# One of three threshold counts moved to ScalarE, as a sum of signs, in 11 of 15 search steps

**Trace summary.** One profiled execution on the slowest core, in us unless ns is written; L12 is line 12 of the kernel. 1 busy time (PEld: TensorE's weight loads), 2 busy tenths in 40 slices (PEclk: granted clock), 3 DMA queues, 4 the chain that ended last, 5 costly groups with the idle time before them and its releaser, 6 DMA issues. The chain is left out here.

```text
span 1782.4 us, 21965 instructions
## 1 busy us (share of the span) xinstructions
PE 1387.3 (78%) x7148; PEld 982.6 (55%) x7148; DVE 1094.5 (61%) x2344; ACT 786.0 (44%) x1509; POOL 916.9 (51%) x685
## 2 busy tenths in 40 slices
PE   3599999999869994866698883787682059999993
PEld 2366666665624452545466562777682037777662
DVE  4889999997359975889233333788886213333231
ACT  0277777776457752326133322354453023333330
POOL 6756767766322221000488871004375727777877
PEclk9879999988979885996799996998896579999997
DMA  7821111111001113940455542011121135554422
GB/s 65 73 45 48 49 40 48 50 36 48 12 1 48 48 48 79 178 69 0 93 99 84 97 63 52 13 47 52 51 72 47 56 82 85 86 82 64 79 44 25
DMA packets 178464, 105.09 MB, mean 59 GB/s; under 512 B 50854, under 2 KB 166851, under 8 KB 178371
## 3 DMA queue, kind: packets, MB, share of 16 engines
q1 hardware_dynamic: 137922, 74.17, 17.2%
q0 software_dynamic: 40448, 29.78, 14.1%
HBM read 58.60 MB, written 48.12 MB: 60 GB/s over the span
## 5 line engine op out<-in xcount | busy, mean ns | idle before, releaser
L2315 POOL DMA_INDIRECT out_dram<-mo_yo,mo_ids x160 | 250.2, 1564 | 94.2 <-issue 53.4
L256 DVE SCALAR_TENSOR_TENSOR cnx_y<-top_hT,tok_cw,cnx_y 128x1012 f32<-128x1012 f32 (+2 forms) x192 | 275.7, 1475 | 6.8 <-ACT cnx_y L337 1.9
L1834 POOL DMA_INDIRECT table<-att_rows,att_sloti x128 | 128.7, 1005 | 221.5 <-DVE att_rows L2047 183.4
L2330 ACT ACTIVATE mo_hs<-mo_psh,mo_b 128x512 f32<-128x512 f32 x160 | 109.9, 687 | 188.1 <-PE mo_psh L2382 188.1
L2382 PE MATMUL mo_psh<-mo_xT,mo_w 128*128 128x512 f32 x320 | 147.2, 603 | 8.9 <-DVE mo_gw L2339 4.4
L1464 POOL DMA_INDIRECT moe_xg<-xrows,top_idx x64 | 62.0, 969 | 173.7 <-POOLq L42 150.6
L2393 PE MATMUL mo_pso<-mo_w,mo_hs 128*128 128x128 f32 x1280 | 149.6, 275 | 1.5 <-DVE mo_yo L2350 1.5
L471 PE MATMUL cnx_psw<-cnx_yn,tok_w 128*128 128x512 f32 x256 | 145.2, 696 | 3.8 <-DVE cnx_yn L266 2.1
L420 POOL TENSOR_TENSOR cnx_w2s<-tok_w,cnx_gs 128x512 f32<-128x512 f32 x64 | 114.1, 1801 | 65.2 <-DVE cnx_gs L279 65.0
L2393 PEld LDWEIGHTS mo_pso<-mo_w,mo_hs 128*128 128x128 f32 x1280 | 146.2, 192 | 2.2 <-DVE mo_yo L2350 1.7
L2346 DVE TENSOR_TENSOR mo_yo<-mo_pso,mo_b 128x512 f32<-128x512 f32 x40 | 27.7, 691 | 185.3 <-DMA out_dram<-mo_yo,mo_ids 152.3
(11 more groups left out here) (399 smaller groups left out, 3026.5 us busy)
## 6 DMA issues: line engine op xcount, KB each, us to landing
cnx_inv<-inv SPq DMA_DIRECT2D x32, 512.0 KB, 3.7
table<-sel_empty SPq DMA_DIRECT2D x8, 1370.0 KB, 24.2
mo_xg<-table SPq DMA_DIRECT2D x40, 274.0 KB, 3.1
moe_w<-L_ffn_w_dram SPq DMA_DIRECT2D x32, 256.0 KB
ybuf<-lru_ho SPq DMA_DIRECT2D x8, 512.0 KB, 3.2
xrows<-lru_x SPq DMA_DIRECT2D x8, 512.0 KB, 3.3
att_h<-ybuf SPq DMA_DIRECT2D x8, 512.0 KB, 5.0
out_dram<-att_h SPq DMA_DIRECT2D x8, 512.0 KB, 3.2
```

The lines of the kernel that those rows point to most:

```text
L256: last = dve.scalar_tensor_tensor(dst[:, :, a:b], src[:, :, a + o:b + o], w["cw"][:, n // NU, t:t + 1], dst[:, :, a:b], ALU.mult, ALU.add)
L1834: pool.indirect_dma_start(table, bass.IndirectOffsetOnAxis(ap=sloti[:, m % 2, q, t:t + 1], axis=0), rows_out[:, m % 2, t, :], None).then_i ...
L2315: pool.indirect_dma_start(out, bass.IndirectOffsetOnAxis(ap=ids[:, i, t:t + 1], axis=0), yo[:, p.u, t, :], None, bounds_check=T - 1, oob_i ...
L2330: act.activation(hs[:, p.u, m, :], psh[:, m, :], ACT.Gelu, bias=b1[:, p.e, m:m + 1])\
```

**Starting point.**

| | before |
|---|---|
| time, median of 3 | 1776.57 us |
| time of the profiled execution | 1784.15 us |
| its span | 1782.4 us |
| VectorE busy in the span | 1094.5 us (61%) |
| ScalarE busy in the span | 786.0 us (44%) |
| TensorE busy in the span | 1387.3 us (78%) |
| the search, from its first count to the end of its last step | 709 to 786 us of the span |
| stretch 709.00 to 785.40: VectorE busy | 67.97 of 76.40 us |
| the same stretch: TensorE busy, granted clock | 60.06 us, 0.94 |
| the same stretch: ScalarE busy | 20.41 us |

**Computes.**

```python
logits = jnp.einsum('gsd,de->gse', xg, gate_w)
probs = jax.nn.softmax(logits, axis=-1)
flat_probs = probs.transpose(2, 0, 1).reshape(En, T)
scores, tok_idx = jax.lax.top_k(flat_probs, cap)     # En = 16, T = 8192, cap = 512
...
shared = jax.nn.gelu(xf @ sw1 + sb1) @ sw2 + sb2
out = (routed + shared).reshape(Bn, Sn, Dn)
```

**Change tried.** In steps 3 to 13 (11 of the 15) VectorE counts two candidates instead of three. For the third it makes an odd integer form of the candidate (`odd`) with one small instruction, ahead of its own counts. ScalarE turns it into a bias (`less`), runs the function Sign over all of `pT` with a sum per partition (`signs`), and turns this sum into a count in column 2 of `cnt`. TensorE's sum over the partitions waits for both engines. On ScalarE, in program order, the instructions of step n stand ahead of the four GELUs of an even step n, and behind those of step n-1 where n is odd.

```diff
+    SIGNED = range(3, STEPS - 1)
+    BIG = 2.0 ** 100
+    NUDGED = BIG * (1.0 + 2.0 ** -23)
...
+            pool.memset(mid[:, :], T / SEG / 2)
             pool.memset(one[:, :], 1.0)
...
             act.wait_ge(s_w, 64)
-            for q in range(PIECES):
-                for m in range(HT):
-                    act.wait_ge(s_hid, HT * q + m + 1)
-                    act.activation(hs[:, m, :], psu[:, m % 2, :], ACT.Gelu_apprx_tanh, bias=b1[:, m:m + 1])\
-                        .then_inc(s_gel, 1)
+            act.wait_ge(s_one, 1)
+
+            def above(n):
+
+                if n in SIGNED:
+                    act.wait_ge(s_odd, n - SIGNED[0] + 1)
+                    act.activation(less[:, :], odd[:, :].bitcast(F32), ACT.Copy, scale=-BIG)
+                    act.drain()
+                    act.activation(junk[:, 2, :], pT[:, :], ACT.Sign, bias=less[:, 0:1], scale=NUDGED, accum_out=signs[:, 0:1])
+                    act.drain()
+                    act.activation(cnt[:, 2:3], signs[:, :], ACT.Identity, bias=mid[:, 0:1], scale=0.5).then_inc(s_sgn, 1)
+
+            for n in range(STEPS):
+                above(n)
+                if n % 2 == 0:
+                    q = n // 2
+                    for m in range(HT):
+                        act.wait_ge(s_hid, HT * q + m + 1)
+                        act.activation(hs[:, m, :], psu[:, m % 2, :], ACT.Gelu_apprx_tanh, bias=b1[:, m:m + 1])\
+                            .then_inc(s_gel, 1)
...
                 now, then = n % 2, (n + 1) % 2
-                for i in range(1, 4):
+                if n in SIGNED:
+                    dve.tensor_scalar(odd[:, :], cand[:, now, 3:4], 1, None, ALU.bitwise_or).then_inc(s_odd, 1)
+                for i in range(1, 3 if n in SIGNED else 4):
                     last = dve.tensor_scalar(junk[:, i - 1, :], pT[:, :], cand[:, now, i:i + 1].bitcast(F32), None, ALU.is_ge,
                                              ALU.add, accum_out=cnt[:, i - 1:i])
                 last.then_inc(s_cnt, 1)
...
                 pe.wait_ge(s_cnt, n + 1)
+                if n in SIGNED:
+                    pe.wait_ge(s_sgn, n - SIGNED[0] + 1)
                 pe.matmul(psc[:, 0:3], k["same"][:, :], cnt[:, 0:3], start=True, stop=True).then_inc(s_sum, 1)
```

More of the change, by code:

```diff
@@ L1117, in select_tokens @@
         junk = s.sb("junk", [P, 3, T // SEG], BF16)
+        odd = s.sb("odd", [P, 1], I32)
+        less, signs, mid = s.sb("less", [P, 1]), s.sb("signs", [P, 1]), s.sb("mid", [P, 1])
         gt = s.sb("gt", [P, T // SEG])
@@ L1150, in select_tokens @@
         s_oh, s_ob, s_ov, s_li = s.sem2("oh"), s.sem2("ob"), s.sem2("ov"), s.sem2("li")
+        s_odd, s_sgn = s.sem("odd"), s.sem("sgn")
         s_end, s_mine, s_moved = s.sem("end"), s.sem("mine"), s.sem("moved")
```

**Effect.** Slower: a run takes 0.76% more time than it did.

The changed kernel took 1794.42 us (median of 5 runs, 1790.45 to 1797.86), the kernel before 1776.79 us in the same series (5 runs, 1775.15 to 1786.81). The ratio is 1.0076 with a 95% interval from 1.0050 to 1.0103: slower by 9 to 18 us. The forecast was 1783.4 us, at most 1788.5.

What follows compares the result with a forecast made beforehand. VectorE was taken to bound a serial 15-step search. Odd steps losing 10.8 us less 4.0 us gained in even steps made it 6.8 us slower: 1783.4 us, range 1779.5 to 1788.5 us.

Steps and rivals of the forecast that it cites:

- The direction and its reason: Whole kernel: slower by over 0.2%, chance 0.86, as odd-step signs on in-order ScalarE start only behind the GELUs.
- The size of the odd steps: Search steps 3 to 13, six odd: TensorE's sum starts 1.8 us later than before, 10.8 us lost.
- The even steps: Search steps 4 to 12, five even: ScalarE's 2.0 us hide behind VectorE's counts; about 0.8 us each, 4.0 us gained.
- table loads: ScalarE, each change between GELU and Sign: taken as needing none; if needed, much slower than the sum; no separate chance.

**Why the prediction was wrong.**

The change moves one of three threshold counts from VectorE to ScalarE in 11 of 15 serial search steps. It made the kernel slower, ratio 1.0076 (1.0050 to 1.0103), 1794.42 us where 1783.4 had been forecast. The main cause is that in odd steps ScalarE gets to the signs only after four GELUs of the step before: in the trace these six steps took 39.98 us instead of 30.41. A second cause comes out of the first. TensorE then stands idle for 2.63 us, and in four of the six cases its clock falls to 1.2 GHz (a granted clock of 0.50) for most of the products that follow. With two products whose results are not used put into each of those waits, and nothing else changed, the search lost 4.4 us from step 3 on instead of 12.4, so 8.0 us are the clock's. The trace of the changed kernel gives the same size by itself: its six blocks of 16 products took 8.95 us more than at 3.82 us each, and 0.9 of them fell into time that the last step had to spare. Together: 9.6 lost in odd steps, 8.0 by the clock, 5.3 gained in even steps, about 12.3 us of loss.

**The direction and its reason: right.** The forecast said that the signs of an odd step queue behind the GELUs on an engine that works in order. With signs in the odd steps alone the kernel was slower, ratio 1.0057 (1.0034 to 1.0081); with signs in the even steps alone it was faster, 0.9966 (0.9951 to 0.9982). Without the shared expert's GELUs every signed step took 4.00 us against 5.15 of an unsigned one, so ScalarE's chain is short enough in itself.

**The size of the odd steps: nearly right.** Forecast 1.8 us each, 10.8 in six; measured 1.6 each, 9.6. ScalarE needed 1.91 us from the end of the GELU to TensorE's sum (751.76 to 753.67), not 2.0; with a distance of 0.22 us before, that would be 1.7, and the GELUs themselves started slightly sooner behind the even step's sum than before.

**The even steps: the step that failed.** The forecast was that "about 0.8 us" are gained in each of five, 4.0 us, because `down`, the 16 products of TensorE behind the odd sum, would be through after 3.8 us as before. Measured, the even steps lost 2.8 us. `down` took 3.82 us in two of the six pairs, 5.45 us in two and 6.64 to 6.69 us in two, at a granted clock of 0.50 in the worst of them. The sum of the even step stands behind it in TensorE's queue, so an even step that could have taken 3.87 us took 5.5 or 6.9, and even the last step, in which nothing was changed, took 6.95 instead of 4.96. The forecast had the new idle time in its hands, the 0.95 us for which TensorE waited there before plus its own 1.8 us, but took every duration of TensorE from a trace in which it idled less than 1 us in these places and had a clock of 0.96. With the clock kept up the even steps gained 5.3 us, more than the forecast: four of the five gained 1.09 us each, as the sum began 0.16 us before the modelled end of `down`, where the forecast had it at that end and took off 0.1 us for VectorE's small work. The whole would then have been 4.4 us slower, below the 6.8 that the forecast added up.

The rows show what went ahead of the fall: pairs of steps with 2.63 us of idle time fell to the lower clock sometimes, those with 0.92 us never in the search with the added products, nor those with 1.32 us in the kernel with signs in even steps alone. The Trainium skill, "TensorE: Matmul & The Clock Gate", section "What's actually happening", puts it so: "the default state is throttled, and activity releases the throttle". This agrees with the run in which added, useless products shortened the search. An idle TensorE does not cause the loss by itself: in the run with signs in odd steps alone, the 2.63 us gaps preceded slow and fast `down` alternately. Why a given gap does or does not lead to a fall stays open.

**The range** ended at 1788.5 us and had no room for the clock. The trace of the kernel before had its price. Order of time, TensorE alone, the first `up` of the search, behind 5.22 us without work ahead of the first sum and at a granted clock of 0.50, and a later one:

```profile
713.47 3.76 PE L1339 MATMUL sel_psu<-top_x2T,sel_w 128*128 128x512 f32 x4
...
724.85 3.87 PE L1339 MATMUL sel_psu<-top_x2T,sel_w 128*128 128x512 f32 x8
```

Half as many records took nearly as long. An upper bound estimated from that: the 16 products at half the clock take at most 7.6 us instead of 3.8, less the 0.9 us that an even step had in hand, so each of the six even steps could be up to 2.9 us longer than before, 17 us in all, where the forecast had 4.0 us gained. The forecast named only table loads as a way to be much slower, and there were none.

**What to carry to other kernels.**

When an engine with spare time is given a share of a serial chain, ask what stands ahead of that share in its queue at that moment; its busy share over the stretch (20 of 76 us here) says nothing about it. The same change in the five even steps alone, where the queue is empty, is a gain of 3 to 9 us of 1781. And where a change makes TensorE wait longer between short bursts, price its products at both clocks: the loss appears in work that the change did not touch.

**What the runs showed of the hardware.**

- The same 32 records of `down` took 3.82 us at a granted clock of 1.00 and 6.64 us with the clock at 0.50 for most of them. The fall came after the start of the idle time, and not always within it. Ahead of the slow block of step 11 TensorE had no work from 773.70 on; its clock was 1.00 until 775.50, 0.72 in the mean from there to 776.30, and 0.50 when the sum began, which took 0.56 us instead of 0.36. In step 9 the clock was 1.00 through the whole wait, 0.90 in the mean of the first 1.5 us of `down` and 0.50 in the next 1.5 us, when TensorE had long been at work. So the work that pays can come well behind the wait, and the stretch of the wait read alone would have shown no harm in step 9.
- Sign over 128x1024 with a bias from a tile and a sum per partition took 1148 ns, its accumulator read 186 ns, and no table load was needed next to GELU. The Trainium skill, "ScalarE: Activation LUTs", section "What ACT_TABLE_LOAD costs", has 0.833 ns per element and 280 ns for an instruction with a bias from a tile; the estimate from that page is 1133 ns, and the trace agrees within 15 ns.
- ScalarE's one-column Identity with a bias from a tile took 295 ns, its one-column Copy without one 197 ns. They differ in function as well as in the bias, and no run here separates the two.
